# Router stage and expert stage of a routed feed-forward layer, run as one stage

**Trace summary.** The page is one execution under the profiler, slowest core; times in us unless marked ns, Lnnn a source line. Parts: engine busy times, 40 slices in busy tenths (PEclk is TensorE's granted clock), DMA queues, the critical chain, the costliest instruction groups (busy, mean ns, idle before and its releaser), DMA issues.

```text
span 3348.4 us, 51696 instructions
## 1 busy us (share of the span) xinstructions
PE 2830.1 (85%) x14193; PEld 2131.7 (64%) x14193; DVE 2551.7 (76%) x8017; ACT 1614.6 (48%) x3251; POOL 1828.6 (55%) x1908
## 2 busy tenths in 40 slices
PE   1999798999999999999999998655554999999955
PEld 1666476666667777777777776333324888888844
DVE  2667499999999999999999998777772444444456
ACT  0434355555556566666666665655541222222234
POOL 0000177777777777777777775277775444444410
PEclk9999899999999999999999999677767999999987
DMA  5556499999999999999999998444434677777789
GB/s 163 177 176 179 140 419 401 397 419 417 413 413 413 414 411 416 413 412 413 413 415 413 414 414 332 166 137 135 145 112 153 214 213 215 213 215 212 217 323 384
DMA packets 333044, 1009.54 MB, mean 301 GB/s; under 512 B 44492, under 2 KB 66764, under 8 KB 332716
## 3 DMA queue, kind: packets, MB, share of 16 engines
q0 software_dynamic: 215808, 759.59, 56.6%
q1 hardware_dynamic: 117036, 247.65, 23.8%
HBM read 859.65 MB, written 147.42 MB: 301 GB/s over the span
## 4 chain that ended last, share of the span: by engine, by line
DMA 27%; PE 24%; DVE 21%; POOL 9%; issue 8%; ACT 8%; SPq 2%; ACTq 0%; POOLq 0%; DVEq 0%
DMA patch<-patch_table,index 21%; DVE banks L880 11%; PE banks L1393 9%; PE banks L1383 6%; DVE blend L880 6%; PE banks L1225 5%; POOL patch L518 5%; POOL patch_table L529 4%; DMA out_y<-res 3%; DMA patch_table<-tok,to_row 2%; PE banks L1374 2%; ACT zsh L573 1%; ACT banks L618 1%; ACT tok L689 1%; ACT hid L728 1%
## 5 line engine op out<-in xcount | busy, mean ns | idle before, releaser
L518 POOL DMA_INDIRECT patch<-patch_table,index x1296 | 1225.3, 945 | 843.2 <-DVE bnmv L892 402.0
L1279 PE MATMUL banks<-samp,wdcn 128*128 128x256 f32 x5184 | 1228.0, 380 | 0.0
L880 DVE SCALAR_TENSOR_TENSOR banks<-patch,weight,banks 128x256 f32<-128x256 f32 x2592 | 1109.1, 483 | 53.4 <-ACT banks L618 39.7
L1279 PEld LDWEIGHTS banks<-samp,wdcn 128*128 128x128 f32 x5184 | 936.1, 191 | 100.8
L618 ACT ACTIVATE banks<-patch,weight 128x256 f32<-128x256 f32 x1296 | 616.8, 478 | 621.7 <-DMA patch<-patch_table,index 609.1
L1266 PE MATMUL banks<-ident,blend 128*128 128x128 f32 x2592 | 479.0, 294 | 106.4 <-DVE blend L880 99.3
L880 DVE SCALAR_TENSOR_TENSOR blend<-patch,weight,banks 128x256 f32<-128x256 f32 x1296 | 560.8, 474 | 0.0
L1266 PEld LDWEIGHTS banks<-ident,blend 128*128 128x128 f32 x2592 | 261.5, 141 | 405.5 <-issue 300.8
L546 POOL DMA_INDIRECT results<-yrow,dest_i x320 | 307.1, 960 | 346.0 <-DVE yrow L1130 269.2
L625 ACT ACTIVATE samp<-banks 128x512 f32<-128x512 f32 x648 | 376.0, 580 | 61.6 <-PE banks L1279 60.8
L529 POOL DMA_INDIRECT patch_table<-tok,to_row x288 | 296.0, 1028 | 182.9 <-DVE to_row L1068 102.0
(11 more groups left out here) (164 smaller groups left out, 2329.9 us busy)
## 6 DMA issues: line engine op xcount, KB each, us to landing
wexp<-in_experts SPq DMA_DIRECT2D x80, 641.0 KB, 4.2
xrow<-patch_table SPq DMA_DIRECT2D x160, 258.0 KB, 2.8
ygot<-results SPq DMA_DIRECT2D x72, 512.0 KB, 7.2
patch_table<-xn SPq DMA_DIRECT2D x48, 576.0 KB, 3.4
patch<-patch_table,index POOLq DMA_INDIRECT x1296, 8.7
xin<-in_x SPq DMA_DIRECT2D x48, 384.0 KB, 3.8
xx<-in_x SPq DMA_DIRECT2D x36, 512.0 KB, 4.8
out_y<-res SPq DMA_DIRECT2D x36, 512.0 KB, 6.4
```

Source lines behind the costliest of these rows:

```text
L518: pool.indirect_dma_start(patch[:, n % SLOTS, :], None, table[0:ENTRIES], bass.IndirectOffsetOnAxis(ap=index[:, tile, k:k + 1], axis=0),). ...
L880: ins = nc.vector.scalar_tensor_tensor(blend[:, t % 2, j] if c == CORNERS - 1 else acc, patch[:, n % SLOTS, c * C:(c + 1) * C], weight[:, ...
L1279: last = nc.tensor.matmul(cv_ps[g % 2][:, m], wdcn[:, h, k, m * P:(m + 1) * P], samp[:, t % 2, h], start=(k == 0 and h == 0 and m == 0), s ...
```

**Timings so far.**

- median of 3 runs: 3348.68 us (3348.37 to 3350.79)
- profiled execution, its own time: 3350.33 us
- its span: 3348.4 us
- mean granted clock of TensorE: 0.942

**Computes.**

```python
x = x + conv_bn_relu(ln_c(x))                  # deformable convolution
t = to_tokens(x)                               # 18432 x 256
u = ln_t(t)
probs = softmax(u @ router_w.T)                # 8 experts
rw, re = top_k(probs, 2)
rw = rw / max(rw.sum(-1), 1e-12)
combine[arange(N)[:, None], re] = rw
out = u
for e in range(8):
    h = gelu(u @ w1[e] + b1[e])
    out = out + combine[:, e:e+1] * (h @ w2[e] + b2[e])
x = from_tokens(t + out)
```

**Change tried.** Router and experts become one stage of 49 steps with four quarters each. A step holds the parts of one router group, spread over three steps in all, and from step 9 on four half-blocks of the experts, one in each quarter. VectorE keeps a list of the blocks that have filled, with their first row and expert; SyncE reads the list and loads each block once the groups up to a fixed one have been scattered. The eight blocks that are still open at the end come last. To fit in memory and PSUM together, the stage has 3 token buffers in place of 6, one PSUM buffer in place of two for the tokens, for the transposed rows and for the results of the second layer, and three buffers for loaded rows in place of two. Weights are loaded in two parts.

```diff
-DEPTH = 6
-TOKBUF = 6
+TOKBUF = 3
...
+ROWBUF = 3
+DESTS = 6
+HALF_BLOCKS = 2 * BLOCKS
+MOVING = BLOCKS - EXPERTS
+FIRST = 9
+STEPS = FIRST + BLOCKS // 2
+SPREAD = 10
...
+        xT_ps = banks[:, 0, :].rearrange("p (h n) -> p h n", n=HB)
+        y_ps = banks[:, 1, :].rearrange("p (j c) -> p j c", c=C)
...
+        t1_ps = banks[:, 4:6, :].rearrange("p b (t c) -> p (b t) c", c=C)
...
+                def load_rows(m):
+                    k, u = m // 2, m % 2
+                    groups = min(MGROUPS, (k + 8) // 2 + 1)
+                    if u == 0:
+                        sp.wait_ge(listed, groups if k < MOVING else MGROUPS + 1)
+                        for q in range(TOKBUF):
+                            sp.wait_ge(scattered[q], 16 * TOP * MT * ((groups - q + TOKBUF - 1) // TOKBUF))
+                        first_row[0] = sp.value_load(block_list[0:1, 0, k:k + 1], min_val=0, max_val=(BLOCKS - 1) * BLOCK)
+                    if m >= ROWBUF:
+                        sp.wait_ge(rows_transposed, m - ROWBUF + 1)
+                        sp.wait_ge(dest_done, m - ROWBUF + 1)
+                    sp.dma_start(xrow[:, m % ROWBUF], rows[bass.ds(first_row[0] + u * HB, HB), :]
+                                 .rearrange("(p j) c -> p j c", p=P)).then_inc(rows_in[m % ROWBUF], 16)
+                def load_first_layer(k):
+                    if k < MOVING:
+                        e = sp.value_load(block_list[0:1, 1, k:k + 1], min_val=0, max_val=EXPERTS - 1)
+                        expert[0] = experts[:, bass.ds(e, 1), :].rearrange("p e w -> p (e w)")
+                    else:
+                        expert[0] = experts[:, k - MOVING, :]
+                    if k >= 2:
+                        sp.wait_ge(h_done, 2 * k - 2)
+                    sp.dma_start(w1s[:, k % 2].rearrange("p h c -> p (h c)"), expert[0][:, 0:W2_AT]).then_inc(w1_in[k % 2], 16)
+                    sp.dma_start(b1s[:, k % 4], expert[0][:, B1_AT:]).then_inc(w1_in[k % 2], 16)
+                def load_second_layer(k):
+                    if k >= 2:
+                        sp.wait_ge(y_ready, 2 * k - 2)
+                    sp.dma_start(w2b2[:, k % 2], expert[0][:, W2_AT:B1_AT]).then_inc(w2_in[k % 2], 16)
...
+                for s in range(STEPS):
+                    for q in range(4):
+                        m = 4 * (s - FIRST) + q + 4
+                        if 0 <= m < HALF_BLOCKS:
+                            load_rows(m)
+                            if m % 2 == 0:
+                                load_first_layer(m // 2)
+                            else:
+                                load_second_layer(m // 2)
+                        if q == 2 and s + 2 < MGROUPS:
+                            sp.wait_ge(x1_done, s + 1)
+                            load_tokens(s + 2)
...
+                def scatter(g, part):
+                    if part == 0:
+                        pool.wait_ge(slots_done, g + 1)
+                    for n in range(2 * part, 2 * part + 2):
+                        pool.indirect_dma_start(
+                            rows, bass.IndirectOffsetOnAxis(ap=to_row[:, g % TOKBUF, n:n + 1], axis=0),
+                            tok[:, g % TOKBUF, n % MT, :], None).then_inc(scattered[g % TOKBUF], 16)
+                def scatter_results(m):
+                    pool.wait_ge(y_ready, m + 1)
+                    pool.wait_ge(dest_done, m + 1)
+                    for j in range(HJ):
+                        pool.indirect_dma_start(results, bass.IndirectOffsetOnAxis(ap=dest_i[:, m % DESTS, j:j + 1], axis=0),
+                                                yrow[:, m % 2, j], None).then_inc(y_out[m % 2], 16)
+                for s in range(STEPS):
+                    for q in range(4):
+                        n = 4 * (s - FIRST) + q
+                        if 1 <= n <= HALF_BLOCKS:
+                            scatter_results(n - 1)
+                        g, part = (s - 2, q - 2) if q >= 2 else (s - 3, q + 2)
+                        if 0 <= g < MGROUPS:
+                            scatter(g, part)
+                scatter_results(HALF_BLOCKS - 1)
...
+                def gelu(m):
+                    act.wait_ge(h_done, m + 1)
+                    if m >= 2:
+                        act.wait_ge(y_done, m - 1)
+                    for h in range(HALVES):
+                        last = nc.scalar.activation(hid[:, m % 2, h], h_ps[m % 2][:, h], ACT.Gelu, bias=b1s[:, m // 2 % 4, h:h + 1])
+                    last.then_inc(gelu_done, 1)
+                relu(0)
+                for s in range(STEPS):
+                    for q in range(4):
+                        n = 4 * (s - FIRST) + q
+                        if 0 <= n + 1 < HALF_BLOCKS:
+                            gelu(n + 1)
+                        if q == 0 and 1 <= s <= MGROUPS:
+                            tokens_out(s - 1)
+                        if q == 1 and 1 <= s <= MGROUPS:
+                            logits_out(s - 1)
+                        if q == 1 and s + 1 < MGROUPS:
+                            relu(s + 1)
+                        if q == 2 and 1 <= s <= MGROUPS:
+                            exps(s - 1)
+                        if q == 2 and s < MGROUPS:
+                            token_deviation(s)
+                        if q == 3 and s < MGROUPS:
+                            tokens(s)
...
+                def open_blocks(g):
+                    dve.wait_ge(ranks_read, g + 1)
+                    nc.vector.tensor_tensor(over[:], place[:], limit[:].unsqueeze(1).to_broadcast(wide), ALU.is_ge)
+                    nc.vector.tensor_tensor(crossed[:], ends[:], limit[:], ALU.is_gt).then_inc(dve_slots, 1)
+                    nc.vector.tensor_scalar(finished[:, 0], limit[:], -float(BLOCK), None, ALU.add)
...
+                def list_blocks(g):
+                    first, count = done_blocks(g)
+                    for a in range(2):
+                        last = nc.vector.tensor_tensor(entry[:, a, 0:count], opened[:, 0:count],
+                                                       finished[:, a].unsqueeze(1).to_broadcast([P, count, EXPERTS]), ALU.mult)
+                    last.then_inc(listing, 1)
+                    dve.wait_ge(listing, 3 * g + 1)
+                    for a in range(2):
+                        last = nc.vector.reduce_sum(entries[:, a, 0:count], entry[:, a, 0:count], AX_X)
+                    last.then_inc(listing, 1)
+                    dve.wait_ge(listing, 3 * g + 2)
+                    nc.vector.tensor_tensor(starts[:, :, first:first + count], starts[:, :, first:first + count],
+                                            entries[:, :, 0:count], ALU.add).then_inc(listing, 1)
+                    dve.wait_ge(listing, 3 * g + 3)
+                    nc.vector.tensor_copy(block_list[:, :, first:first + count], starts[0:1, :, first:first + count]).then_inc(listed, 1)
...
+                def copy_rows(m):
+                    dve.wait_ge(rows_transposed, m + 1)
+                    if m >= 2:
+                        dve.wait_ge(h_done, m - 1)
+                    nc.vector.tensor_copy(xT[:, m % 2], xT_ps).then_inc(rows_copied, 1)
...
+                def places_of(m):
+                    k, u = m // 2, m % 2
+                    dve.wait_ge(rows_in[m % ROWBUF], (m // ROWBUF + 1) * 16)
+                    if m > 0:
+                        dve.wait_ge(dest_done, m)
+                    now = xrow[:, m % ROWBUF]
+                    if k < MOVING - EXPERTS:
+                        link_dest(nc.vector.tensor_scalar(second[:], now[:, :, C + 1], starts[:, 1, k:k + 1], float(N), ALU.not_equal, ALU.mult))
+                        nc.vector.tensor_tensor(dest_i[:, m % DESTS], second[:], now[:, :, C], ALU.add).then_inc(dest_done, 1)
...
+                def add_bias(m):
+                    dve.wait_ge(y_done, m + 1)
+                    if m >= 2:
+                        dve.wait_ge(y_out[m % 2], m // 2 * (16 * HJ))
+                    nc.vector.tensor_tensor(yrow[:, m % 2], y_ps, b2s[:, m // 2 % 2].unsqueeze(1).to_broadcast([P, HJ, C]),
                                             ALU.add).then_inc(y_ready, 1)
...
+                for s in range(STEPS):
+                    for q in range(4):
+                        n = 4 * (s - FIRST) + q
+                        placing = 2 <= s < MGROUPS + 2
+                        gating = 1 <= s <= MGROUPS
+                        entering = s < MGROUPS
+                        if q == 0 and placing:
+                            read_ranks(s - 2)
+                        if q == 0 and gating:
+                            residual(s - 1)
+                        if q == 0 and entering:
+                            add_x(s)
+                        if q == 1 and placing:
+                            open_blocks(s - 2)
+                        if q == 2 and gating:
+                            center_logits(s - 1)
+                        if q == 2 and entering:
```

(178 more changed lines are left out.)

517 lines of the change are left out of this document (113 added, 404 removed).

**After the run.** New time over old: 0.966, so faster.

The changed kernel takes 3233.89 us (median of 4 runs, 3231.63 to 3239.41) against 3348.52 us before (median of 4 runs), a ratio of 0.966 with a 95% interval of 0.9643 to 0.9677: 115 us less. The profiled execution took 3234.43 us, its span is 3232.6 us.

What follows compares the result with a forecast made beforehand. Three engines near 20 us bound the merged step, PE fullest at 20.8, taken as 24: 130 + 672 + 191 = 993, about 1003 us with start and end against 1087 before, 84 us less; 3265 us, range 3190 to 3350.

Steps and rivals of the forecast that it cites:

- Before, 1087 us for both stages: Old router and expert stages: 36 groups x 11.4 = 410, 80 blocks x 7.96 = 637, fill and drain about 40 us.
- the two things that pay: The old pipeline's drain and the idle PE of the router stage, said to pay for the 84 us gain.
- Nine router steps at 14.5 us: Steps after the change with router work alone, each group's chain less spread: estimated 14.5 us a step, 130 us.
- A merged step of 24 us: Twenty-eight steps holding one group and two blocks each: PE needs 20.8 us, taken as 24 us, 672 us in all.
- The allowance of 3 us for waits between engines: Merged step taken as 24 us over PE's 20.8: three engines near 20 us, fixed order, fewer buffers.
- Twelve steps of experts alone at 15.9 us: Last steps, after the router groups: expert work stays at 15.9 us a step, 191 us.
- Both stages together: Router and expert stages after the change: sum 993 us, with start and end about 1003, 84 us less.
- The rival of the prediction: Merged step stretched to 28 us by waits and slower PE clock: 112 us back, about 3375 us; chance of slower 0.20.
- That GpSimd's scatters held the old router stage: Old router stage's ring: a scatter costs 1.03 us and some 0.28 us of issue; ScalarE's tokens wait for scatters.

**Why the prediction held, and which of its terms were off.**

The forecast was 3265 us (3190 to 3350) and a gain of 84 us; measured were 3233.89 us and 115 us.

The main cause is the overlap of the router with the experts, and it was forecast. With the first expert step moved from 9 to 38, so that the same instructions run one stage after the other, the kernel took 3482.2 us in place of 3233.9: the overlap is worth 248 us. It first pays for what the change costs: without it the kernel is 134 us slower than the old one, about 95 us in the two stages and 37 us ahead of them, where the sampling stage got longer. In the two stages the loss comes from a group of the router alone, which now takes 15.6 us against 11.4. TensorE waits 6.4 us of these for VectorE to choose the experts of the same group; before, the same matmul waited 0.2 us a group. That fits the group's chain, which spans three steps in place of six, but no run changed the spread alone.

Step by step:

- "Before, 1087 us for both stages" was too low: from the batch statistics to the last stage it took 1120.7 us. The groups and the blocks were right (410 and 637), fill and drain were 74 us and not 40. After the change the steps add up to 958 us and some 9 us are left over, so about 65 us of the gain are the fill and drain that are gone, which the prediction named as one of the two things that pay.
- "Nine router steps at 14.5 us": 15.6 us, 10 us too little in the sum.
- "A merged step of 24 us" was the term most off: 22.35 us, 46 us over 28 steps. The work of two engines was sized well: TensorE is busy 20.5 us a step (20.8 forecast), and GpSimd 8.1 + 7.7 us with 4.6 us of issue, 20.4 (20.2 forecast). VectorE is busy about 17 us, not near 20. The allowance of 3 us for waits between engines was too large: two waits of TensorE on VectorE are left, 0.95 and 0.87 us.
- "Twelve steps of experts alone at 15.9 us": right, 16.0.
- Both stages together came to 966.7 us where 1003 were forecast; the stages fell by 154 us, not 84.
- Not in the sum at all: the sampling stage, untouched by the diff's logic, took 35.7 us longer. The change takes buffers away ahead of the one that receives the gathers, which by a count of the buffers moves its start off a multiple of 512 bytes; the gathers fell from 413 to 404 GB/s in a stage that they hold (DMA share 1.02). With 64 bytes of pad more, and nothing else, the stage took 1685 us and the kernel 3203.2 us.
- The nearness of the forecast total is in part luck. Two stages that gave 70 us more than forecast and a sampling stage that took 36 us back partly cancel; with the pad, and so without the second, the gain is 145 us where 84 were forecast, though 3203.2 us still lies inside the range.
- The rival of the prediction, waits and a lower clock that stretch the merged step to 28 us, did not come: the clock is 1.00 there. It was a real danger all the same. With VectorE's list of the filled blocks moved to a later place in its order, one wait of TensorE went away, the other grew from 0.87 to 1.72 us, the clock fell to half behind it in 18 of 26 steps, and the kernel took 3259.6 us.
- That GpSimd's scatters held the old router stage was read from the page before and not tested by a run. The 64.9 us in 360 that ScalarE's tokens waited for them are gone in the merged stretch.

What holds the merged step: not GpSimd's scatters, for with those of the results replaced by plain stores on GpSimd's own queue the step was 22.37 us and the time 3231.1. The step is the sum of TensorE's 20.5 us at full clock and its two waits on VectorE. It is not TensorE's work alone: with half of the second layer left out, 3.5 us of work a step, its waits went from 1.8 to 4.6 us a step, the clock from 1.00 to 0.91, and the kernel took 3256.4 us. Nor is it VectorE's order alone: with the list moved, VectorE waited 1.17 us for ScalarE's standard deviation of the tokens at a point where it had not waited before, and the step was 22.05 us even where the clock stayed full. So a chain through VectorE and ScalarE runs close beside TensorE's work, and shortening one of the two alone made no run faster. How short the step would be without the waits was not run.

**What to carry to other kernels.**

Two stages that load different engines, run one after the other, can be worth merging even if one of them becomes slower alone. Add up the work of every engine per merged step, and take the fullest one plus the waits that its order leaves, here 20.5 + 1.8 us; the waits are no constant, and grew when TensorE's work was cut. A change of buffers moves all buffers behind them: look at the addresses of those that transfers fill in a stage that the transfers hold, and compare the untouched stages of both traces first. Judge a new order by the longest single wait of TensorE and the clock behind it, not by the sum of its waits.

**What the runs showed of the hardware.**

- The start of a buffer that indirect gathers fill: at a multiple of 512 bytes, by a count of the buffers, the gathers run at 413 GB/s, 448 bytes past one at 404, and with 64 bytes of pad more at 413 again. The pad moves the buffers behind it too, so that it is this buffer that counts is argued from the gathers' rate.
- TensorE's clock: with waits of 0.95 and 0.87 us in each step of 22.35 us it stays at 1.00 (2.4 GHz); with one wait of 1.72 us in place of both, the total being smaller, it fell to 0.50 (1.2 GHz) behind the wait in 18 of 26 steps, which then took 23.74 us in place of 22.05. The Trainium skill, "TensorE: Matmul & The Clock Gate", section "HAM oscillation — how this bites in real kernels", tells of a kernel in which waits for data send the clock back to half again and again. The run agrees in kind, here with waits for VectorE and with 1.69 us as the price of each fall.
- Less work for TensorE cost time here: with half of the second layer's matmuls left out the kernel was 22 us slower (3256.4 against 3233.9).
- Three loads of ScalarE's function tables stand in each merged step, 1.28 us each, and two of them lie in the chain that VectorE waits for once its own work is shorter.
